# A transformer tower on one core: the multiplication by the spread sums gets a step for each batch, the last group norm a shorter chain and fill products

## The chip, the cores and the metric

The kernel runs on one core of a Trainium2 chip. The metric is the device time of one execution in microseconds (us), the median of three runs.

## The reference

Four batches of 512 tokens of width 256 pass through softmax attention with 16 heads, then a linear (retention) attention with a group norm over each head, then a low-rank feed-forward part. One class token stands ahead of the tokens in the second and third part.

```python
h = L0_tok(x)                         # softmax attention, 16 heads of 16, and w_out
h = concatenate([cls_tok, h])
h = h + L0_attn(layernorm(h))         # S = g*S + k v; y = S q; group norm; Wo
h = h + L0_ffn(layernorm(h))          # gelu(x U1 V1 + b1) U2 V2 + b2
...
mean = out.mean(axis=(1, 3), keepdims=True)      # in L0_attn: over tokens and the head's features
var = out.var(axis=(1, 3), keepdims=True)
out = (out - mean) * rsqrt(var + EPS)
out = out.reshape(B, L, D) * gn_weight + gn_bias
return out @ Wo.T
```

## The kernel before

The softmax attention of a batch is 64 steps; in each, TensorE makes a 128x512 tile of scores for the row maxima (read by VectorE, 23 steps ahead) and one for the exponentials (read by ScalarE), each with two PSUM banks in turn, and every fourth step four products with the values. All other work of the neighbouring batches is laid between the steps by tables that give each stage a step (`AT`, `AT_OPEN`, `AT_FIRST`, `AT_LAST`), and every engine goes through the same list in order. After the last step of the last batch comes the list `END`, which has no attention steps between its stages. For half of the heads the softmax sums are taken out of the attention's output by DMA, inverted (`OVER_LAG`), spread over the partitions by another DMA (the last of `MOVES`), and multiplied in by VectorE in the stage `NM`, at the step `NORMAL`. The group norm of the retention is the chain `Y0`/`Y1` (statistics of each feature), `GM` (product that gives the head's mean), `GV` (product that gives the head's variance), `GZ` (scaling, split into a high and a low part), `WO0`/`WO1` (product with the output weights).

Of the kernel before, what the change touches and what calls it, by code (L numbers as in the profile page):

```python
# [30 lines left out]
ALU = mybir.AluOpType  # L31
# [7 lines left out]
P = 128  # L39
# [31 lines left out]


AT = {
# [7 lines left out]
}  # L81
BESIDE = ("NM", "VT0", "CS", "CN", "XS", "SQ0", "SK0", "SQ1", "SK1", "LA", "SS", "GZ", "LB")
FRONT_STAGES = ("FQ0", "FK0", "FQ1", "FK1", "FV0", "FV1", "XS", "SQ0", "SK0", "SQ1", "SK1")


AT_OPEN = {
    "FQ0": 3, "FK0": 4, "FQ1": 5, "FK1": 7, "FV0": 8, "FV1": 16, "SQ0": 3, "SK0": 6, "SQ1": 15, "SK1": 16, "XS": 6,
}
AT_FIRST = {
    "FQ0": (-20, -19), "FK0": (-18, -16, -16), "FQ1": (-14, -13, -11), "FK1": (-10, -8), "FV0": (-7, -5, -4, -3),  # L90
    "FV1": (-4, -3, -2, -1), "SQ0": -14, "SK0": -12, "SQ1": -3, "SK1": -3,
}
END_FIRST = 4
END = [
    (B - 1, "VT0/0/2"), (B - 2, "U1/0/2 U1/1/2"), (B * NG - 1, "NR"), (B - 2, "H0"), (B - 1, "VT0/1/2 VT1"),
    (B - 2, "H1"), (B - 1, "OP0 OP1"), (B - 2, "H2 H3"), (B - 1, "LA"), (B - 2, "Q0 Q1 H4 H5"), (B - 1, "HT0"),
    (B - 2, "Q2 Q3"), (B - 1, "HT1 RQ0/0/2 RQ0/1/2 RK0 RK1 RV0/0/2 RV0/1/2 KT0 KT1 RV1 A00 A01"),
    (B - 1, "KV0/0/3 KV0/1/3 KV0/2/3 KV1 SS"), (B - 2, "Q4 Q5"), (B - 1, "A02 A03 RQ1 Y0/0/2 Y0/1/2"),
    (B - 2, "H6"), (B - 1, "A10 A11"), (B - 2, "H7"), (B - 1, "A12 A13 Y1"), (B - 2, "Q6"),
    (B - 1, "GM GV GZ WO0 WO1/0/2 WO1/1/2 LB"), (0, "CW"), (B - 2, "Q7"), (0, "CS"), (B - 1, "HU0/0/2 HU0/1/2 HU1"),  # L100
    (B - 2, "V0/0/2 V0/1/2"), (0, "CN"), (B - 1, "U1"), (B - 2, "V1"), (0, "CT"), (B - 1, "H0 H1 H2"), (0, "CU"),
    (B - 1, "H3 H4 H5"), (0, "CH"), (B - 1, "H6 H7 Q0 Q1 Q2 Q3 Q4 Q5 Q6 Q7"), (0, "CQ"), (B - 1, "V0 V1"),
    (0, "CV"),
]
AT_LAST = {
# [5 lines left out]
}  # L111

VECTOR_BEHIND = ("A10", "FK0", "FQ1", "FV0", "H1", "H2", "H4", "H7", "HU0", "HU1", "KV1", "Q0", "Q1", "Q2", "Q3", "Q5", "RQ0", "RV0", "SK0", "SQ1", "SS", "WO0", "Y1")
SCALAR_BEHIND = ("A02", "A10", "A12", "FK0", "KT0", "KV0", "LB", "OP0", "Q0", "Q4", "Q5", "Q6", "RQ0", "RQ1", "RV0", "SK0", "SQ0", "V1", "WO0", "WO1")

VALUES_FIRST, VALUES_BEHIND = (), (2, 6, 10)

PAIRS = ("VT", "HT", "HU")

CLS_START = {"C0": 28, "C1": 33, "C2": 36, "C3": 40, "C4": 44}  # L120
NR_LAG = 4


MOVED = NG // 2
OVER_LAG, NORMAL, MOVES = 7, 50, [0, 4, 9]
MT_EARLY = 6

REP = [27, 2]  # L130
V_COPY = [47, 0]
V_COPY_FIRST = [-47, -38]
REST_LOAD, CLASS_NORM = 5, 25
W_SPLIT = [-62, -62, -57, 29, 34, 34, 35, 37, 38, 42]
X_LOAD = 61
WARM, WARM_AGAIN = 9, 4


Piece = namedtuple("Piece", "at of")
# [3 lines left out]
def stages(it, in_pieces=False):  # L143
# [19 lines left out]
    for t in range(STEPS):  # L163
        step = STEPS * it + t
        if it == 0:
            for name, at in CLS_START.items():
                place(t, name, 0, at, t)
        n = (step - NR_LAG) // GS - 1
        if (step - NR_LAG) % GS == 0 and 0 <= n < B * NG and n % NG >= MOVED:
            out.append((t, "NR", n, WHOLE))  # L170
        if it >= 0 and t == NORMAL:
            out.append((t, "NM", it, WHOLE))
        table = AT_LAST if it == B - 1 else AT
        for name in table:
            front = name in FRONT_STAGES
            if name in AT_FIRST:
                place(t, name, 1, AT_FIRST[name], step)
            b = 1 if it < 0 and name == "XS" else it + 1 if front else it - 1
            if not 0 <= b < B or (front and b == 1 and it >= 0):
                continue  # L180
            if it >= 0 or name in AT_OPEN:
                place(t, name, b, (AT_OPEN if it < 0 else table)[name], t)
        if (step + MT_EARLY) % GS == 0 and 0 <= (step + MT_EARLY) // GS < B * NG:
            out.append((t, "MT", (step + MT_EARLY) // GS, WHOLE))
# [47 lines left out]
def vit_tower(nc, xt, front_weights, front, rest, weights, cls, out):  # L232
# [7 lines left out]
    with ExitStack() as ctx:  # L240
# [146 lines left out]
        def bank(key):  # L387
            return ps[use[key][0]]
# [151 lines left out]
        def _(pe):  # L540
# [14 lines left out]
                            last = mm(o, x[:, k, left], y[:, k, right], n + k == 0, n + k == len(pairs) + KC - 2)  # L555
                return last

            def tokens_out(key, lhs, weights, i, mine, low_ready=None):

                pairs = [(lhs[m], weights[n]) for m, n in ((0, 0), (0, 1), (1, 0))] if isinstance(lhs, list) else [(lhs, weights)]  # L560
                of = 2 * KC * len(pairs)
                for n, (x, y) in enumerate(pairs):
                    for a in range(2):
                        at = slice((2 * i + a) * P, (2 * i + a + 1) * P)
                        for k in range(KC):
                            count = 2 * KC * n + KC * a + k
                            if mine(count, of):
                                if n == len(pairs) - 1 and a == k == 0 and low_ready:
                                    low_ready()
                                last = mm(bank(key)[:, a * D:(a + 1) * D], x[:, k, at], y[:, k, :], count == 0,  # L570
                                          count == of - 1, True)
                if mine(of - 1, of):
                    inc_full(last, key)
# [36 lines left out]
            def stage(name, b, piece):  # L610
# [12 lines left out]
                if begin and (name[0] not in "AQ" or name == "Q0"):  # L623
                    wait_free(pe, key)
                o = bank(key)
                if name == "MT":
                    pe.wait_ge(max_done, GS * (b + 1))
                    pe.wait_ge(small_in, 16)
# [121 lines left out]
                    pe.wait_ge(g_mean, b + 1)  # L750
                    inc_full(mm(o[:, 0:KC], w("headmean"), gmv[:, :, 0], True, True), key)
                elif name == "GV":
                    pe.wait_ge(g_dev, b + 1)
                    inc_full(mm(o[:, 0:KC], w("headmean"), gd[:, :], True, True), key)
                elif name in ("WO0", "WO1"):
                    if begin and name == "WO0":
                        pe.wait_ge(z_high, KC * (b + 1))
                    tokens_out(key, z, rwo, int(name[2]), mine, lambda: pe.wait_ge(z_done, KC * (b + 1)))
                elif name == "U1":
                    if begin:  # L760
                        pe.wait_ge(t_high, highs["HU1", b])
# [269 lines left out]
        def _(dve):  # L1031
# [50 lines left out]
            def stage(name, b):  # L1082
# [115 lines left out]
                elif name in ("Y0", "Y1"):  # L1198
# [2 lines left out]
                    if b == 0 and ft == 0:  # L1201
                        wait_drained(dve, ("C4", 0))
                    if b:
                        dve.wait_ge(g_dev, b)
                        dve.wait_ge(z_done, KC * b)
                    vlink(nc.vector.tensor_copy(y[:, ft, S:S + 1], yc[:, ft:ft + 1]))
                    half = (S + 2) // 2
# [4 lines left out]
                    last = nc.vector.bn_aggr(gmv[:, ft, :], gst[:, ft, :, :].rearrange("p a b -> p (a b)"))  # L1212
                    if ft:
                        last.then_inc(g_mean, 1)
                    else:
                        vlink(last)
                elif name == "GM":
# [3 lines left out]
                    if b:  # L1221
                        dve.wait_ge(z_done, KC * b)
                        wait_full(dve, ("GV", b - 1))
                    inc_drained(nc.vector.tensor_scalar(gmu[:, :], bank(key)[:, 0:KC], -1.0, None, ALU.mult), key)
                    wait_drained(dve, key)
                    vlink(nc.vector.tensor_tensor(gvar[:, :], gmv[:, :, 0], gmu[:, :], ALU.add))
                    vlink(nc.vector.tensor_tensor(gvar[:, :], gvar[:, :], gvar[:, :], ALU.mult))
                    nc.vector.tensor_tensor(gd[:, :], gvar[:, :], gmv[:, :, 1], ALU.add).then_inc(g_dev, 1)
                elif name == "GV":
                    wait_full(dve, key)  # L1230
                    dve.wait_ge(g_dev, b + 1)
                    inc_drained(nc.vector.tensor_scalar(gvar[:, :], bank(key)[:, 0:KC], EPS, None, ALU.add), key)  # L1232
                elif name == "GZ":

                    dve.wait_ge(g_rstd, b + 1)
                    if b:
                        dve.wait_ge(z_high, KC * b)
                    vlink(nc.vector.tensor_tensor(gscale[:, :], grs[:, :], w("gnw"), ALU.mult))
# [261 lines left out]
```

## Time and profile before

| what | value |
|---|---|
| median of 3 runs (lowest to highest) | 449.52 us (448.66 to 449.93) |
| profiled execution: its own time, span | 450.54 us, 448.7 us |
| busy share of TensorE, VectorE, ScalarE, GpSimd | 93%, 72%, 56%, 19% |
| busy TensorE, VectorE from 410 to 420 us; granted clock | 3.58 us, 5.71 us; 0.82 |
| busy TensorE, VectorE from 420 to 430 us; granted clock | 8.77 us, 7.60 us; 0.84 |
| granted clock of the stretches of 50 us from 100 to 350 us | 1.00 |

The span is what the profile covers. The clock is the share of full speed that TensorE was granted. A busy TensorE is not TensorE at its peak, as matmuls overlap. In the rows below, a bracket tells how long the engine was idle before the instruction and what released it.

### The profile page before, as it was taken

Reading aid. Unit: us, or ns where it says so; the run is one execution under the profiler, and the core shown is the slowest. Engines: PE = TensorE matmul, PEld = TensorE weight load, DVE = VectorE, ACT = ScalarE, POOL = GpSimd, SP = SyncE. Lnnn points to the kernel's source line nnn. Section 1 sums busy time; section 2 is a strip of 40 time slices with the busy share of each in tenths; the row PEclk is TensorE's granted clock in tenths of the full one; section 3 lists DMA queues with packets and bytes.
Section 4 is the critical chain, followed back from the end, with each engine's and each line's share of the span. In section 5 each row is a group of like instructions: output and inputs, shape, how many; then the busy total and the mean of one; then the engine's idle time right before and its main releaser. Section 6 shows DMA issues by size and latency. Waiting matters only on the chain. (4 is left out here: it accounts for less than half of the span.)

```text
span 448.7 us, 7541 instructions
## 1 busy us (share of the span) xinstructions
PE 415.3 (93%) x2731; PEld 221.5 (49%) x2731; DVE 324.1 (72%) x684; ACT 250.8 (56%) x440; POOL 85.5 (19%) x88
## 2 busy tenths in 40 slices
PE   8899999899999988999999988998999898997697
PEld 3554233225665564325665464324575433585473
DVE  6788777789558996589558995589669844656662
ACT  4457768576663557676663557664363667412141
POOL 4472016114420012014420012011000011100120
PEclk9999989999999999999999999999999999999699
DMA  5727004233000502053000502042000020000011
GB/s 203 203 56 289 15 23 134 25 110 81 1 15 3 142 13 25 1 153 83 3 12 3 141 16 24 1 122 68 1 15 2 12 28 0 1 1 0 1 50 47
DMA packets 21821, 23.85 MB, mean 53 GB/s; under 512 B 5132, under 2 KB 19608, under 8 KB 21528
## 3 DMA queue, kind: packets, MB, share of 16 engines
q1 hardware_dynamic: 21784, 23.36, 18.9%
q8 instruction: 22, 0.36, 0.3%
q14 instruction: 15, 0.12, 0.1%
HBM read 6.31 MB, written 2.10 MB: 19 GB/s over the span
## 5 line engine op out<-in xcount | busy, mean ns | idle before, releaser
L1336 DVE TENSOR_REDUCE negmax<-mx_ps 128x1 f32<-128x512 f32 x256 | 165.7, 681 | 52.8 <-PE mx_ps L542 51.7
L1016 ACT ACTIVATE probs<-st_ps 128x512 f32<-128x512 f32 x256 | 146.2, 598 | 98.4 <-PE st_ps L542 96.8
L542 PE MATMUL mx_ps<-kr,qr 96*128 96x512 bf16 x256 | 99.4, 390 | 9.2 <-DVE negmax L1336 6.1
L542 PE MATMUL st_ps<-qr,kr 98*128 98x512 bf16 x256 | 97.5, 383 | 1.2 <-ACT probs L1016 0.7
L542 PEld LDWEIGHTS mx_ps<-kr,qr 96*128 96x128 bf16 x256 | 25.3, 99 | 98.8 <-DVE negmax L1336 71.3
L542 PE MATMUL pv_ps<-probs,vaug 128*32 128x512 f32 (+1 forms) x524 | 73.2, 603 | 0.0
L542 PEld LDWEIGHTS st_ps<-qr,kr 98*128 98x128 bf16 x256 | 25.0, 98 | 16.4 <-ACT probs L1016 8.4
L1424 POOL TENSOR_TENSOR grs<-gvar,mhalf 128x2 f32<-128x2 f32 x4 | 2.8, 690 | 119.4 <-DVE gvar L1232 119.4
L1393 POOL TENSOR_TENSOR vaug<-vstage,fpack 128x512 f32<-128x512 f32 x8 | 10.1, 1273 | 74.0 <-PE pv_ps L542 74.0
L542 PEld LDWEIGHTS pv_ps<-probs,vaug 128*32 128x32 f32 (+1 forms) x524 | 14.4, 110 | 17.9 <-issue 15.6
L1367 POOL TENSOR_TENSOR rstd<-rstd,mhalf 128x2 f32<-128x2 f32 x16 | 11.4, 710 | 53.9 <-DVE rstd L1072 53.9
L542 PE MATMUL ps<-hid 32*128 32x128 f32 (+1 forms) x228 | 18.7, 281 | 1.3 <-DVE qkf L1195 1.3
L542 PEld LDWEIGHTS ps<-hid 32*128 32x128 f32 (+1 forms) x228 | 16.2, 187 | 7.2 <-issue 4.2
L919 ACT ACTIVATE split<-ps,hbias 128x512 bf16<-128x512 f32 x16 | 11.1, 693 | 12.4 <-PE ps L542 11.9
L1026 ACT COPY oT<-pv_ps 128x512 f32<-128x512 f32 x16 | 9.4, 585 | 14.1 <-PE pv_ps L542 14.0
L1410 POOL TENSOR_TENSOR qkf<-qkf,split 128x512 f32<-128x512 f32 x12 | 13.9, 1160 | 16.2 <-ACT qkf L921 16.1
L1416 POOL TENSOR_TENSOR split<-qkf,split 128x512 bf16<-128x512 f32 x12 | 14.0, 1165 | 12.6 <-ACT split L926 12.3
L1155 DVE TENSOR_TENSOR hid<-ps,rpack 128x512 f32<-128x512 f32 x12 | 8.3, 688 | 7.8 <-PE ps L542 7.8
L987 ACT ACTIVATE hid<-ps,rpack 128x512 f32<-128x512 f32 x19 | 11.4, 698 | 3.2 <-PE ps L542 3.2
L542 PE MATMUL ps<-hid,rpack 128*32 128x512 f32 x96 | 13.0, 600 | 0.0
L1376 POOL TENSOR_TENSOR weights_low<-hid,weights_high 128x512 fp32r<-128x512 f32 (+2 forms) x8 | 10.7, 1338 | 11.3 <-ACT weights_high L1010 10.7
L542 PE MATMUL ps<-x_high,weights_high 128*128 128x512 f32 x30 | 12.0, 482 | 0.3 <-ACT x_high L950 0.3
(310 smaller groups left out, 708.9 us busy)
## 6 DMA issues: line engine op xcount, KB each, us to landing
qr<-split SPq DMA_DIRECT2D x48, 128.0 KB, 2.5
kr<-split SPq DMA_DIRECT2D x48, 128.0 KB, 2.4
hid<-weights SPq DMA_DIRECT2D x1, 1920.0 KB, 9.8
hn<-xt SPq DMA_DIRECT2D x3, 512.0 KB, 3.6
out_dram<-hn SPq DMA_DIRECT2D x6, 256.0 KB
rpack<-rest SPq DMA_DIRECT2D x1, 1223.0 KB, 5.8
moved<-oT SPq DMA_DIRECT2D x8, 128.0 KB, 2.6
sums<-rows SPq DMA_DIRECT2D x4, 256.0 KB
```

The source lines that it names most:

```text
L542: return nc.tensor.matmul(o, a, b, start=start, stop=stop, skip_group_check=check)
L919: nc.scalar.activation(split[:, i, 0, half, :], bank(key)[:, :], ACT.Identity, bias=hbias[:, i, half:half + 1], scale=0.5).then_inc(first_ ...
L987: inc_drained(nc.scalar.activation(tails[b].hid[:, f, :], bank(key)[:, :], ACT.Gelu_apprx_tanh, bias=w("b1")[:, f:f + 1]), key)
L1016: nc.scalar.activation(probs[:, kt % 2, j, :], st_ps[:, step % 2, :], ACT.Exp).then_inc(exp_done, 1)
L1026: nc.scalar.copy(oT[:, :], pv_ps[:, :]).then_inc(o_ready, 1)
L1155: inc_drained(nc.vector.tensor_tensor(dst[:, ft, :].rearrange("p (a n) -> p a n", a=QT), bank(key)[:, :].rearrange("p (a n) -> p a n", a=Q ...
L1336: nc.vector.tensor_reduce(negmax[:, n % 2, m % GS:m % GS + 1], mx_ps[:, m % 2, :], AX, ALU.max, negate=True).then_inc(max_done, 1)
L1367: nc.gpsimd.tensor_tensor(rstd[:, at], rstd[:, at], mhalf[:, at], ALU.pow).then_inc(ln_rstd, 1)
L1376: nc.gpsimd.tensor_tensor(low, whole(name), high, ALU.subtract).then_inc(w_low, 1)
L1393: nc.gpsimd.tensor_tensor(vaug[:, :, heads, 0:2 * HD:2], vstage[:, :, features].rearrange("p q (h d) -> p q h d", d=HD), bias, ALU.add)\
L1410: nc.gpsimd.tensor_tensor(qkf[:, i, :], qkf[:, i, :], split[:, i, 0, half, :], ALU.subtract).then_inc(qk_rest, 1)
L1416: nc.gpsimd.tensor_tensor(split[:, i, 2, half, :], qkf[:, i, :], split[:, i, 1, half, :], ALU.subtract).then_inc(qk_parts, 1)
```

## The change

`NORMAL` becomes a list with one step for each batch: 60, 52, 52, 54 in place of 50. The first two `MOVES` go from 0 and 4 to 2 and 5; the one that issues the spreading DMA stays at 9. In the last batch, `FILL` products, whose results are overwritten, are issued ahead of the `GM`, `GV` and first `WO0` products. In all batches the deviation from the mean is computed straight from PSUM, EPS is added ahead of time, the square and the addition are one instruction for each feature tile, and the negated mean is written after them. `WO0`, `WO1`, `OP0`, `OP1` and the value products take the first contraction tile of both token tiles ahead of the second; `WO0` starts when the first high tile is there. Nearly all tables of steps and the order of `END` are laid anew.

```diff
 AT = {
...
-    "RV0": (17, 18, 18, 18), "RK1": 15, "A00": 25, "Y0": 28, "KV0": 23, "RV1": (18, 19, 21), "A02": 26, "A03": 26,
...
+    "KT0": (20, 21), "RV0": (18, 18, 20), "KT1": 22, "RK1": (18, 18, 19), "Y0": 28, "KV0": 24, "A00": 25, "A02": 26,
...
 END = [
-    (B - 1, "VT0/0/2"), (B - 2, "U1/0/2 U1/1/2"), (B * NG - 1, "NR"), (B - 2, "H0"), (B - 1, "VT0/1/2 VT1"),
...
+    (B - 1, "VT0/0/4 VT0/1/4"), (B - 2, "U1"), (B - 1, "VT0/2/4"), (B * NG - 1, "NR"), (B - 2, "H0"),
...
+    (B - 1, "KV1 SS A02 A03"), (B - 2, "Q4"), (B - 1, "RQ1 Y0 A10 A11 A12/0/2 A12/1/2"), (B - 2, "H6 Q5"),
+    (B - 1, "A13"), (B - 2, "H7"), (B - 1, "Y1"), (B - 2, "Q6"), (B - 1, "GM GV GZ WO0 WO1 LB"), (0, "CW"),
...
 PAIRS = ("VT", "HT", "HU")
+FILL = {"GM": 4, "GV": 3, "WO0": 10}
...
-OVER_LAG, NORMAL, MOVES = 7, 50, [0, 4, 9]
+OVER_LAG, NORMAL, MOVES = 7, [60, 52, 52, 54], [2, 5, 9]
...
-REP = [27, 2]
-V_COPY = [47, 0]
+REP = [29, 6]
+V_COPY = [47, 1]
...
-        if it >= 0 and t == NORMAL:
+        if 0 <= it < B and t == NORMAL[it]:
             out.append((t, "NM", it, WHOLE))
...
-                    for a in range(2):
-                        at = slice((2 * i + a) * P, (2 * i + a + 1) * P)
-                        for k in range(KC):
-                            count = 2 * KC * n + KC * a + k
+                    for k in range(KC):
+                        for a in range(2):
+                            at = slice((2 * i + a) * P, (2 * i + a + 1) * P)
+                            count = 2 * KC * n + 2 * k + a
...
+                                if n == a == 0 and k == 1 and second_ready:
+                                    second_ready()
...
                 o = bank(key)
+                if begin and b == B - 1:
+                    for _ in range(FILL.get(name, 0)):
+                        mm(o, split[:, 0, 0, 0, 0:P], split[:, 0, 0, 0, :], True, True)
...
                 elif name == "GV":
-                    pe.wait_ge(g_dev, b + 1)
+                    pe.wait_ge(g_dev, KC * (b + 1))
...
                     if begin and name == "WO0":
-                        pe.wait_ge(z_high, KC * (b + 1))
-                    tokens_out(key, z, rwo, int(name[2]), mine, lambda: pe.wait_ge(z_done, KC * (b + 1)))
+                        pe.wait_ge(z_high, KC * b + 1)
+                    tokens_out(key, z, rwo, int(name[2]), mine, lambda: pe.wait_ge(z_done, KC * (b + 1)),
+                               lambda: pe.wait_ge(z_high, KC * (b + 1)))
...
                         last.then_inc(g_mean, 1)
+                        dve.wait_ge(g_mean, b + 1)
+                        vlink(nc.vector.tensor_scalar(gmv[:, :, 1], gmv[:, :, 1], EPS, None, ALU.add))
...
+                    vlink(nc.vector.tensor_tensor(gvar[:, :], gmv[:, :, 0], bank(key)[:, 0:KC], ALU.subtract))
+                    for ft in range(KC):
+                        nc.vector.scalar_tensor_tensor(out=gd[:, ft:ft + 1], in0=gvar[:, ft:ft + 1], scalar=gvar[:, ft:ft + 1],
+                                                       in1=gmv[:, ft, 1:2], op0=ALU.mult, op1=ALU.add).then_inc(g_dev, 1)
                     inc_drained(nc.vector.tensor_scalar(gmu[:, :], bank(key)[:, 0:KC], -1.0, None, ALU.mult), key)
-                    wait_drained(dve, key)
-                    vlink(nc.vector.tensor_tensor(gvar[:, :], gmv[:, :, 0], gmu[:, :], ALU.add))
-                    vlink(nc.vector.tensor_tensor(gvar[:, :], gvar[:, :], gvar[:, :], ALU.mult))
-                    nc.vector.tensor_tensor(gd[:, :], gvar[:, :], gmv[:, :, 1], ALU.add).then_inc(g_dev, 1)
```

## Rows read from the trace of the kernel before

**Rows 1.** Waits of VectorE: total us, times, longest us.
```profile
DVE moved L1117 <- DMA sums<-rows: 5.8, 2, 3.4
```

**Rows 2.** Timeline of 80 to 88 us: start, us, instruction, idle time before it.
```profile
85.24 0.69 DVE L1117 TENSOR_TENSOR moved<-moved,sums 128x512 f32<-128x512 f32 x1 [2.36 <-DMA sums<-rows]
...
86.59 0.39 PE L542 MATMUL mx_ps<-kr,qr 96*128 96x512 bf16 x1 [1.82 <-DVE negmax L1336]
```

**Rows 3.** Timeline of 405 to 449 us, in the last group norm.
```profile
415.19 0.16 DVE L1227 TENSOR_TENSOR gvar<-gvar 128x2 f32<-128x2 f32 x1
...
417.50 1.52 ACT L963 ACTIVATE z_high<-y,gshift,gscale 128x513 fp32r<-128x513 f32 x2 [4.45 <-DVE gshift L1240]
...
419.59 0.69 DVE L1249 TENSOR_TENSOR z_low<-z_full,z_high 128x513 fp32r<-128x513 f32 x1
...
421.01 1.05 PE L542 MATMUL mx_ps<-weights_high,z_low 128*128 128x256 f32 x4
...
423.41 0.63 PE L542 MATMUL mx_ps<-weights_high,z_low 128*128 128x256 f32 x4
```

More of the change, by code:

```diff
@@ L86 @@
 AT_OPEN = {
-    "FQ0": 3, "FK0": 4, "FQ1": 5, "FK1": 7, "FV0": 8, "FV1": 16, "SQ0": 3, "SK0": 6, "SQ1": 15, "SK1": 16, "XS": 6,
+    "FQ0": 3, "FK0": 4, "FQ1": 5, "FK1": 7, "FV0": 10, "FV1": 14, "SQ0": 3, "SK0": 9, "SQ1": 16, "SK1": 16, "XS": 5,
 }
 AT_FIRST = {
-    "FQ0": (-20, -19), "FK0": (-18, -16, -16), "FQ1": (-14, -13, -11), "FK1": (-10, -8), "FV0": (-7, -5, -4, -3),
-    "FV1": (-4, -3, -2, -1), "SQ0": -14, "SK0": -12, "SQ1": -3, "SK1": -3,
+    "FQ0": (-20, -20, -19), "FK0": (-17, -16, -15), "FQ1": (-14, -13, -12), "FK1": (-10, -9, -8),
+    "FV0": (-7, -5, -4, -3), "FV1": (-4, -3, -2, -1), "SQ0": -14, "SK0": -13, "SQ1": -7, "SK1": -5,
 }
@@ L94 @@
 END = [
-    (B - 1, "VT0/0/2"), (B - 2, "U1/0/2 U1/1/2"), (B * NG - 1, "NR"), (B - 2, "H0"), (B - 1, "VT0/1/2 VT1"),
[L96 to L103, printed above, removed]
+    (B - 1, "VT0/0/4 VT0/1/4"), (B - 2, "U1"), (B - 1, "VT0/2/4"), (B * NG - 1, "NR"), (B - 2, "H0"),
+    (B - 1, "VT0/3/4 VT1"), (B - 2, "H1"), (B - 1, "OP0 OP1/0/2 OP1/1/2 LA"), (B - 2, "H2 H3 Q0 Q1 H4 H5"),
@@ new lines @@
+    (B - 1, "HT0"), (B - 2, "Q2 Q3"), (B - 1, "HT1 RQ0 RK0 RK1/0/2 RK1/1/2 RV0 KT0 KT1 RV1 A00 A01 KV0"),
+    (B - 1, "KV1 SS A02 A03"), (B - 2, "Q4"), (B - 1, "RQ1 Y0 A10 A11 A12/0/2 A12/1/2"), (B - 2, "H6 Q5"),
+    (B - 1, "A13"), (B - 2, "H7"), (B - 1, "Y1"), (B - 2, "Q6"), (B - 1, "GM GV GZ WO0 WO1 LB"), (0, "CW"),
+    (B - 2, "Q7"), (0, "CS"), (B - 1, "HU0 HU1"), (B - 2, "V0/0/2 V0/1/2"), (0, "CN"), (B - 1, "U1"), (B - 2, "V1"),
+    (0, "CT"), (B - 1, "H0 H1 H2"), (0, "CU"), (B - 1, "H3 H4 H5 H6"), (0, "CH"),
@@ L104 @@
+    (B - 1, "H7 Q0 Q1 Q2 Q3 Q4 Q5 Q6 Q7"), (0, "CQ"), (B - 1, "V0 V1"), (0, "CV"),
 ]
 AT_LAST = {
[5 rows of a table removed]
-}
-VECTOR_BEHIND = ("A10", "FK0", "FQ1", "FV0", "H1", "H2", "H4", "H7", "HU0", "HU1", "KV1", "Q0", "Q1", "Q2", "Q3", "Q5", "RQ0", "RV0", "SK0", "SQ1", "SS", "WO0", "Y1")
-SCALAR_BEHIND = ("A02", "A10", "A12", "FK0", "KT0", "KV0", "LB", "OP0", "Q0", "Q4", "Q5", "Q6", "RQ0", "RQ1", "RV0", "SK0", "SQ0", "V1", "WO0", "WO1")
[4 rows of a table added]
+}
+VECTOR_BEHIND = ("A10", "FK0", "FQ1", "FV0", "H1", "H2", "H4", "H5", "H6", "HU0", "HU1", "KT1", "KV1", "Q0", "Q1", "Q2", "Q3", "Q5", "Q7", "RK0", "RQ0", "RV0", "SK1", "SQ0", "SQ1", "SS", "XS", "Y1")
@@ L116 @@
+SCALAR_BEHIND = ("A01", "A11", "A12", "FK0", "KT0", "KV0", "LB", "OP0", "Q0", "Q4", "Q5", "RK0", "RQ0", "RQ1", "RV0", "SK0", "SQ0", "V1", "WO0")
 VALUES_FIRST, VALUES_BEHIND = (), (2, 6, 10)
 PAIRS = ("VT", "HT", "HU")
+FILL = {"GM": 4, "GV": 3, "WO0": 10}
 CLS_START = {"C0": 28, "C1": 33, "C2": 36, "C3": 40, "C4": 44}
@@ L124 @@
 MOVED = NG // 2
-OVER_LAG, NORMAL, MOVES = 7, 50, [0, 4, 9]
+OVER_LAG, NORMAL, MOVES = 7, [60, 52, 52, 54], [2, 5, 9]
 MT_EARLY = 6
-REP = [27, 2]
-V_COPY = [47, 0]
-V_COPY_FIRST = [-47, -38]
+REP = [29, 6]
+V_COPY = [47, 1]
+V_COPY_FIRST = [-50, -40]
 REST_LOAD, CLASS_NORM = 5, 25
-W_SPLIT = [-62, -62, -57, 29, 34, 34, 35, 37, 38, 42]
-X_LOAD = 61
-WARM, WARM_AGAIN = 9, 4
+W_SPLIT = [-62, -62, -57, 29, 32, 34, 34, 38, 40, 42]
+X_LOAD = 59
+WARM, WARM_AGAIN = 9, 6
 Piece = namedtuple("Piece", "at of")
@@ L556, in product, with tokens_out @@
                 return last
-            def tokens_out(key, lhs, weights, i, mine, low_ready=None):
+            def tokens_out(key, lhs, weights, i, mine, low_ready=None, second_ready=None):
                 pairs = [(lhs[m], weights[n]) for m, n in ((0, 0), (0, 1), (1, 0))] if isinstance(lhs, list) else [(lhs, weights)]
@@ L1203, in stage @@
                     if b:
-                        dve.wait_ge(g_dev, b)
+                        dve.wait_ge(g_dev, KC * b)
                         dve.wait_ge(z_done, KC * b)
@@ L1223, in stage @@
                         wait_full(dve, ("GV", b - 1))
+                    vlink(nc.vector.tensor_tensor(gvar[:, :], gmv[:, :, 0], bank(key)[:, 0:KC], ALU.subtract))
+                    for ft in range(KC):
+                        nc.vector.scalar_tensor_tensor(out=gd[:, ft:ft + 1], in0=gvar[:, ft:ft + 1], scalar=gvar[:, ft:ft + 1],
+                                                       in1=gmv[:, ft, 1:2], op0=ALU.mult, op1=ALU.add).then_inc(g_dev, 1)
                     inc_drained(nc.vector.tensor_scalar(gmu[:, :], bank(key)[:, 0:KC], -1.0, None, ALU.mult), key)
-                    wait_drained(dve, key)
-                    vlink(nc.vector.tensor_tensor(gvar[:, :], gmv[:, :, 0], gmu[:, :], ALU.add))
-                    vlink(nc.vector.tensor_tensor(gvar[:, :], gvar[:, :], gvar[:, :], ALU.mult))
-                    nc.vector.tensor_tensor(gd[:, :], gvar[:, :], gmv[:, :, 1], ALU.add).then_inc(g_dev, 1)
                 elif name == "GV":
                     wait_full(dve, key)
-                    dve.wait_ge(g_dev, b + 1)
-                    inc_drained(nc.vector.tensor_scalar(gvar[:, :], bank(key)[:, 0:KC], EPS, None, ALU.add), key)
+                    dve.wait_ge(g_dev, KC * (b + 1))
+                    inc_drained(nc.vector.tensor_copy(gvar[:, :], bank(key)[:, 0:KC]), key)
                 elif name == "GZ":
                     dve.wait_ge(g_rstd, b + 1)
+                    wait_drained(dve, ("GM", b))
                     if b:
```

21 rows, old and new, of tables (AT, AT_LAST) are left out of this document.

## The prediction

> In the attention steps TensorE, VectorE and ScalarE are tied by two score banks each, so a wait of VectorE for anything outside the steps soon stops all three. The multiplication by the spread sums is such a wait: it stood 5.8 us in two batches, 3.4 us at the longest [rows 1]. In the first batch VectorE stood 2.36 us and TensorE, with no maximum taken, 1.82 us [rows 2], so about three quarters of the wait reaches the path. The new steps are two to ten later, and the DMA's issue step is unchanged; both waits should vanish. That is 1.8 us for the first and, by the same share, 2.6 us for the longer one: 4.4 us.
>
> At the end the chain is serial. Four products of the first output half with the low part start at 421.01 and last 1.05, those of the second half 0.63 [rows 3]; the granted clock of this stretch is 0.82 to 0.84, part of it at the lower level. If the fill products hold the clock and the first product starts after one of two high tiles (1.52 us for both), the high products are done when the low tile comes at 420.28, and the first half ends near 420.9 instead of 422.06: 1.15 us. The shorter chain saves one instruction of 0.16 us and its hand-over [rows 3], 0.2 us. Together 1.3 us, all on the path.
>
> The sum is 5.7 us. The steps laid anew move work without removing any; I count them as zero, uncertain by 3 us, and take back 1.2 us because VectorE has other work where the multiplication now stands.
>
> The strongest way to the other side is that the new layout makes VectorE or ScalarE late in several batches while the fill products, run at the lower clock, delay the variance and output products: about 452 us.
>
> I predict 445.0 us, 8 times in 10 between 441.5 and 448.8, with chances of 0.80 for faster, 0.11 for no change and 0.09 for slower.

## The result and the profile after

The changed kernel took 444.16 us (median of 13 executions, 442.12 to 446.96) beside 448.78 us for the kernel before (13 executions, 447.84 to 450.49). The ratio is 0.9898 with a 95% interval of 0.9869 to 0.9927, so it is 4.6 us faster. Its profiled execution took 442.75 us, with a span of 440.9 us against 448.7.

The first fence has the waits of VectorE for the spread sums in the changed kernel (total us, times, longest us), the line that answers to [rows 1], and then the multiplication of the first batch on the timeline, which answers to [rows 2].

```profile
DVE moved L1122 <- DMA sums<-rows: 0.5, 1, 0.5
```
```profile
87.85 0.68 DVE L1122 TENSOR_TENSOR moved<-moved,sums 128x512 f32<-128x512 f32 x1
88.45 1.28 DVE L1344 TENSOR_REDUCE negmax<-mx_ps 128x1 f32<-128x512 f32 x2
```

There is no bracket: VectorE no longer stands there. What that gave is read between two copies of the attention output, which come once for each group of four heads. The timelines of ScalarE, first of the kernel before and then of the changed one, show the third and fourth copy.

```profile
83.41 0.58 ACT L1026 COPY oT<-pv_ps 128x512 f32<-128x512 f32 x1 [0.43 <-PE pv_ps L542]
...
98.97 0.59 ACT L1026 COPY oT<-pv_ps 128x512 f32<-128x512 f32 x1 [0.43 <-PE pv_ps L542]
```
```profile
79.55 0.59 ACT L1031 COPY oT<-pv_ps 128x512 f32<-128x512 f32 x1 [0.43 <-PE pv_ps L541]
...
92.97 0.59 ACT L1031 COPY oT<-pv_ps 128x512 f32<-128x512 f32 x1 [0.43 <-PE pv_ps L541]
```

The stretch fell from 15.56 to 13.42 us, by 2.14. Taken over the whole span, with the same marks in both traces (`y` is the output of the retention, ahead of its group norm):

| stretch | before, us | after, us | difference, us |
|---|---|---|---|
| start to the 3rd copy | 83.41 | 79.55 | 3.86 |
| 3rd to 4th copy | 15.56 | 13.42 | 2.14 |
| 4th to 16th copy | 279.49 | 279.11 | 0.38 |
| 16th copy to the last copy into y | 33.99 | 33.96 | 0.03 |
| last copy into y to the end | 36.25 | 34.86 | 1.39 |

These add up to the 7.8 us between the two spans, which is more than the 4.6 us between the medians. The first row is why: some 3 us of it are granted clock. Here are windows from 20 to 24 and from 60 to 64 us, before and then after. In these lines, and in all windows below, the columns are the stretch, its length, the busy time and number of instructions of TensorE, its weight loads, VectorE, ScalarE and GpSimd, then the granted clock, the share of the DMA engines and GB/s.

```profile
20.00:24.00 4.00, 3.92 (x11) 2.44 (x11) 2.00 (x5) 0.54 (x1) 3.50 (x3) 0.57 0.76 206
60.00:64.00 4.00, 4.00 (x18) 1.08 (x18) 2.38 (x5) 2.30 (x4) 1.27 (x1) 0.67 0.03 6
```
```profile
20.00:24.00 4.00, 3.92 (x18) 2.11 (x16) 3.54 (x6) 1.30 (x3) 3.92 (x4) 1.00 0.75 205
60.00:64.00 4.00, 3.88 (x28) 1.76 (x24) 2.74 (x5) 3.06 (x8) 1.81 (x3) 1.00 0.35 91
```

Ahead of the 3rd copy TensorE ran twice for some time at the lower of its two levels (1.2 against 2.4 GHz; 1.00 is the upper) in the profiled execution of before, in that of after not at all: 18 matmuls against 28 from 60 to 64 us. Another 0.74 us of the row lies ahead of the first row maximum (at 18.73 us before, 17.99 after), and is no gain of the change: it came at 17.94 us in the kernel with the fill products alone, whose program is that of before up to there. The number of such early stretches differs between executions of one and the same kernel, so the two profiles show a larger difference than the medians.

In the last group norm the lines that answer to [rows 3] are these:

```profile
410.81 1.52 ACT L968 ACTIVATE z_high<-y,gshift,gscale 128x513 fp32r<-128x513 f32 x2 [4.18 <-DVE gshift L1248]
...
412.90 0.69 DVE L1257 TENSOR_TENSOR z_low<-z_full,z_high 128x513 fp32r<-128x513 f32 x1
...
413.65 0.75 PE L541 MATMUL mx_ps<-weights_high,z_low 128*128 128x256 f32 x4 [0.30 <-DVE z_low L1257]
...
415.19 0.63 PE L541 MATMUL mx_ps<-weights_high,z_low 128*128 128x256 f32 x4
```

The first half's products with the low part now take 0.75 us instead of 1.05, and they wait for VectorE, not for TensorE's own earlier products. The table's last row is read from the last copy into `y`, before and after; to the end it is 448.7 - 412.45 = 36.25 us and 440.9 - 406.04 = 34.86 us:

```profile
412.45 0.59 ACT L983 COPY y<-pv_ps 128x512 f32<-128x512 f32 x1 [2.51 <-PE pv_ps L542]
```
```profile
406.04 0.59 ACT L988 COPY y<-pv_ps 128x512 f32<-128x512 f32 x1 [1.52 <-PE pv_ps L541]
```

### The profile page after: what moved, and what is told of

Its sections match the earlier page's. It is cut to its first block and busy times, and to the rows that moved or that the text cites. A ratio compares the mean times of both kernels' runs of the same rounds, so it can differ in the third digit from the quotient of the medians.

```text
span 440.9 us, 7584 instructions
## 1 busy us (share of the span) xinstructions
PE 415.0 (94%) x2750; PEld 219.5 (50%) x2750; DVE 325.0 (74%) x688; ACT 250.5 (57%) x440; POOL 85.6 (19%) x88
## 5 line engine op out<-in xcount | busy, mean ns | idle before, releaser
L541 PE MATMUL pv_ps<-probs,vaug 128*32 128x512 f32 (+1 forms) x524 | 72.3, 596 | 0.0
L541 PE MATMUL ps<-hid,rpack 128*32 128x512 f32 x96 | 14.0, 600 | 0.0
L1152 DVE TENSOR_TENSOR hT_low<-ps,hT_high 128x512 fp32r<-128x512 f32 x12 | 7.7, 678 | 6.5 <-ACT hT_high L955 6.5
```

The lines of the kernel that those rows point to most:

```text
L541: return nc.tensor.matmul(o, a, b, start=start, stop=stop, skip_group_check=check)
L1152: inc_drained(nc.vector.tensor_tensor(low[:, ft, :], bank(key)[:, :], high[:, ft, :], ALU.subtract), key)
```

## The experiments

All ratios are to the kernel before, run on the same chip. Theory A: the multiplication's wait in the first batch and the clock are what the change gains by. Theory B is the prediction's: three quarters of the waits of both batches.

### The steps of the multiplication and of the first two DMAs alone

```diff
-OVER_LAG, NORMAL, MOVES = 7, 50, [0, 4, 9]
+OVER_LAG, NORMAL, MOVES = 7, [60, 52, 52, 54], [2, 5, 9]
...
```

> The kernel before with only the multiplication's steps and the first two DMA steps of the change. Theory A (the gain of the change is mainly granted clock, and only the first batch's wait was on the path): between the 3rd and the 4th copy of the attention output the stretch gets 2.1 us shorter (15.6 us before, 13.4 us after the change); the last batch's wait of 3.40 us goes too but gives nothing, as the last row maximum is already taken and the time from the 15th to the 16th copy is 11.7 us with and without it. About 2 us less than before. Theory B (the prediction: three quarters of both waits): 4.4 us less than before. The granted clock stays as in the kernel before under both.

Measured: 446.19 us against 448.86, ratio 0.9941 (0.9917 to 0.9964). From the 3rd to the 4th copy it took 13.42 us, from the 15th to the 16th 11.72 us as before. ScalarE's 15th and 16th copy, before and in this kernel:

```profile
366.74 0.58 ACT L1026 COPY oT<-pv_ps 128x512 f32<-128x512 f32 x1 [0.43 <-PE pv_ps L542]
...
378.46 0.58 ACT L1026 COPY oT<-pv_ps 128x512 f32<-128x512 f32 x1 [1.82 <-PE pv_ps L542]
```
```profile
364.59 0.59 ACT L1026 COPY oT<-pv_ps 128x512 f32<-128x512 f32 x1 [0.43 <-PE pv_ps L542]
...
376.31 0.59 ACT L1026 COPY oT<-pv_ps 128x512 f32<-128x512 f32 x1 [1.82 <-PE pv_ps L542]
```

The last batch's wait fell from 3.40 to 0.92 us, and the next wait of VectorE grew. The timelines of VectorE, before (with its last row maxima) and in this kernel:

```profile
358.07 1.28 DVE L1336 TENSOR_REDUCE negmax<-mx_ps 128x1 f32<-128x512 f32 x2
...
369.76 0.69 DVE L1117 TENSOR_TENSOR moved<-moved,sums 128x512 f32<-128x512 f32 x1 [3.40 <-DMA sums<-rows]
...
374.60 1.29 DVE L1147 TENSOR_TENSOR hT_low<-ps,hT_high 128x512 fp32r<-128x512 f32 x2 [2.23 <-ACT hT_high L950]
```
```profile
367.62 0.87 DVE L1117 TENSOR_TENSOR moved<-moved,sums 128x512 f32<-128x512 f32 x1 [0.92 <-DMA sums<-rows]
...
372.45 1.29 DVE L1147 TENSOR_TENSOR hT_low<-ps,hT_high 128x512 fp32r<-128x512 f32 x2 [3.95 <-ACT hT_high L950]
```

`hT_low` comes 2.15 us earlier in this kernel, which is what the first batch had already given. The last batch's wait gave nothing. The trace shows Theory A's 2.14 us; the interval of the ratio holds 2 us and excludes 4.4.

### The multiplication of the first batch alone

```diff
-OVER_LAG, NORMAL, MOVES = 7, 50, [0, 4, 9]
+OVER_LAG, NORMAL, MOVES = 7, [60, 50, 50, 50], [0, 4, 9]
...
```

> The kernel before with the multiplication moved in the first batch alone, from step 50 to 60; the other batches and all DMA steps as before. Theory A (only the first batch's wait was on the path): the same gain as with the steps of all batches and of the DMAs moved: 13.4 us in place of 15.6 us between the 3rd and the 4th copy of the attention output, nothing elsewhere although the last batch's wait of about 3.4 us is still there; about 2.1 us less than before. Theory B (three quarters of each wait): 1.8 us less, so 2.6 us short of what all batches together give (4.4 us).

Measured: 446.85 us against 448.71, ratio 0.9947 (0.9921 to 0.9972), 13.42 us from the 3rd to the 4th copy:

```profile
83.30 0.59 ACT L1026 COPY oT<-pv_ps 128x512 f32<-128x512 f32 x1 [0.43 <-PE pv_ps L542]
...
96.72 0.59 ACT L1026 COPY oT<-pv_ps 128x512 f32<-128x512 f32 x1 [0.43 <-PE pv_ps L542]
```

The last batch's wait was still there:

```profile
367.14 0.69 DVE L1117 TENSOR_TENSOR moved<-moved,sums 128x512 f32<-128x512 f32 x1 [2.98 <-DMA sums<-rows]
```

One number, in one batch, gives all that the new steps of the multiplication and the DMAs give together. Theory B falls for the last batch.

### The code of the last group norm alone, with the old tables

All parts of the diff outside the tables, with `FILL`; in the tables only what is shown.

```diff
+FILL = {"GM": 4, "GV": 3, "WO0": 10}
...
+                            count = 2 * KC * n + 2 * k + a
...
+                        pe.wait_ge(z_high, KC * b + 1)
...
+                    vlink(nc.vector.tensor_tensor(gvar[:, :], gmv[:, :, 0], bank(key)[:, 0:KC], ALU.subtract))
```

> The kernel before, all tables of steps kept, with only the code of the last group norm: fill products, the shorter chain, the early start and the order of the output products. Theory A: the clock of the last group norm stays at its upper level (0.50 from 417 to 422 us before) and from the last copy into y to the end of the span it takes 34.9 us in place of 36.3 us: 1.4 us less than before, nothing elsewhere. Theory B: 1.3 us less by the same route. Rival C: the fill products stand in the way of the small products and the gain is under 0.5 us without the new steps.

Measured: 447.61 us against 448.86, ratio 0.9974 (0.9949 to 0.9999). The clock stayed at 1.00 in the last group norm and the tail took 447.2 - 412.30 = 34.90 us. The new order of `END` is not needed for this gain.

### The fill products alone

```diff
+FILL = {"GM": 4, "GV": 3, "WO0": 10}
...
+                if begin and b == B - 1:
+                    for _ in range(FILL.get(name, 0)):
+                        mm(o, split[:, 0, 0, 0, 0:P], split[:, 0, 0, 0, :], True, True)
```

> The kernel before with only the 17 fill products; the old chain, order and start of the output products stay. Theory A (the tail's gain is the clock that the fill products hold): the clock stays at its upper level from 416 to 423 us and from the last copy into y to the end it takes 35.0 to 35.4 us, against 36.3 us before and 34.9 us with chain and early start as well. Theory C (the shorter chain or the early start is what gives): 35.8 us or more.

Measured: 449.21 us against 448.71, ratio 0.9994 (0.9972 to 1.0017). In the profiled execution the tail took 445.7 - 410.67 = 35.03 us. Windows of the kernel before and of this one in the last group norm:

```profile
416.00:418.00 2.00, 0.04 (x1) 0.00 (x0) 1.04 (x5) 0.51 (x1) 0.69 (x1) 0.59 0.00 0
418.00:420.00 2.00, 0.84 (x4) 0.87 (x5) 1.74 (x4) 1.02 (x2) 0.00 (x0) 0.50 0.00 0
420.00:422.00 2.00, 2.00 (x11) 2.00 (x11) 0.28 (x1) 0.00 (x0) 0.39 (x2) 0.50 0.00 0
```
```profile
416.00:418.00 2.00, 1.15 (x9) 0.84 (x8) 1.74 (x4) 1.11 (x2) 0.00 (x0) 1.00 0.00 0
418.00:420.00 2.00, 1.94 (x17) 1.73 (x16) 1.13 (x3) 0.00 (x0) 0.40 (x2) 1.00 0.00 0
```

Beside the kernel before, the fill products make 1.22 of the 1.39 us of the tail; chain and early start add 0.13 (34.90 us in the kernel above). The kernel before had the shortest of the tails without fill products, though: with the old chain the traces of the three other kernels without them, which change nothing at the end, have 36.77, 36.83 and 37.09 us, so 1.2 to 2.1 us is nearer to what the fill products give there. But the median did not move. Most executions of this kernel had a mean granted clock over the span of 0.992 or less, although the tail of its trace has no low stretch, so more was lost early: those at 0.996 took 447.0 to 447.5 us, those at 0.992 took 448.9 to 449.5.

### The changed kernel without fill products

```diff
-FILL = {"GM": 4, "GV": 3, "WO0": 10}
+FILL = {}
```

> The changed kernel without the 17 fill products. Theory A: TensorE idles between the small products of the last group norm, the clock falls there to its lower level as before the change, the output products run at about 0.21 us each in place of 0.11, and from the last copy into y to the end it takes 0.7 to 1.3 us longer than the 34.9 us of the changed kernel. Rival C: the fill products only fill idle time and the 1.4 us came from the shorter chain and the early start alone: within 0.3 us of the changed kernel in that stretch.

Measured: 443.51 us (6 executions) against 448.86, ratio 0.9888 (0.9855 to 0.9921). The tail of its profiled execution took 442.5 - 406.25 = 36.25 us, 1.39 longer than with them and as long as before the change:

```profile
412.00:414.00 2.00, 1.89 (x8) 1.77 (x9) 1.84 (x3) 0.67 (x1) 0.00 (x0) 0.50 0.00 0
414.00:416.00 2.00, 2.00 (x11) 2.00 (x11) 0.70 (x2) 0.00 (x0) 0.40 (x2) 0.50 0.00 0
416.00:418.00 2.00, 2.00 (x11) 1.75 (x10) 1.33 (x6) 0.00 (x0) 0.69 (x1) 0.50 0.00 0
```

The tail got longer by a little more than the 0.7 to 1.3 us that were expected. The median, again, is no worse than with the fill products: five of the six executions had a mean clock of 0.992 or more, and 0.992 is what this trace has with the low stretch of its tail and no early one.

### Six products ahead of the first scores in place of four

```diff
-WARM, WARM_AGAIN = 9, 4
+WARM, WARM_AGAIN = 9, 6
```

> The kernel before with six products in place of four ahead of the first scores, nothing else. Theory A: the two products more bridge part of the idle time ahead of 18 us, the clock does not fall at 21 us (0.61 and 0.54 from 20 to 24 us before), and the first copy of the attention output comes about 1.7 us earlier. Rival D: whether the clock falls at 21 us is not set by these products (it falls here too, or it falls in some executions of either kernel): no difference in the median beyond 0.5 us.

Measured: 448.66 us against 448.86, ratio 0.9993 (0.9978 to 1.0008). The profiled execution had the upper clock from 20 to 24 us and reached the 1st copy 2.16 us earlier (0.53 of it ahead of the first row maximum), but the low stretch came later, from the idle time of the multiplication's wait on:

```profile
20.00:24.00 4.00, 3.92 (x19) 2.27 (x17) 3.35 (x6) 1.33 (x3) 4.00 (x4) 1.00 0.75 204
60.00:64.00 4.00, 3.87 (x32) 1.75 (x24) 2.87 (x6) 2.98 (x7) 0.87 (x2) 1.00 0.30 76
84.00:88.00 4.00, 4.00 (x15) 0.81 (x14) 2.57 (x5) 1.63 (x3) 0.00 (x0) 0.57 0.00 0
```

The stretch from the 3rd to the 4th copy took 17.15 us here. The two products more are worth nothing that can be measured, as rival D had it.

## Why the prediction was right, and where it was wrong

The prediction gave 445.0 us (441.5 to 448.8), 4.5 us less than before. Measured were 444.16 us, 4.6 us less. The sum came out right although one of its large terms was wrong, and that the other terms made up for it was luck.

- **The main cause.** In the first batch VectorE stood 2.36 us for the DMA of the spread sums, ahead of its multiplication, while row maxima were still due; with two PSUM banks for the maxima, TensorE and ScalarE stopped too. This was predicted, with 1.8 us. It is 2.14 us: between the two copies of the attention output around it (there is one for each group of four heads, 16 in all) the time fell from 15.56 to 13.42 us, and a kernel with nothing but this batch's multiplication ten steps later took 0.9947 (0.9921 to 0.9972) of the time before. It was sized a little low because only TensorE's own idle time of 1.82 us was counted. In some executions the wait cost more: in the traces of two other kernels that have it (two products more ahead of the first scores; the new code of the last group norm on the old tables) the clock fell within three microseconds of its end (0.50 from 85 to 87 us), and the same stretch took 17.15 and 16.96 us. In all four traces without the wait the clock stayed at 1.00 there and the stretch took 13.41 or 13.42 us.
- **The step that failed: the last batch's wait.** VectorE stood 3.40 us there, and the prediction counted 2.6 us by the first batch's share. It gave nothing. With that wait cut to 0.92 us, VectorE's next wait, for the high part of the transposed hidden state, grew from 2.23 to 3.95 us, and the time between the 15th and 16th copy of the attention output stayed at 11.72 us. The row maxima run 23 steps ahead; before the change the last of them ended at 359.35 us, seven microseconds before this wait began. So the attention steps no longer waited for VectorE there. The same instruction with the same releaser was on the path in one batch and off it in another.
- **The tail of the last group norm** was predicted at 1.3 us and took 1.39 us less in the profiled executions (36.25 to 34.86 us from the last copy into `y`, the retention's output, to the end). Nearly all of it is the clock: before, TensorE did almost nothing from 416 to 419 us and then ran its output products at half clock, 0.50 from 418 to 422 us; with the fill products alone it stayed at 1.00 and the tail took 35.03 us. The shorter chain and the early start add 0.13 us with the fill products (34.90 us on the old tables). Without them the tail took 36.25 us, as before: all products of both halves then run at the lower level, and the second half ends as late as before. One trace does not show that they add nothing, as the tail with the old chain and no fill products took from 36.25 to 37.09 us in four traces.
- **What the tail is worth in the median is open.** The code of the last group norm on the old tables gave 0.9974 (0.9949 to 0.9999), the fill products alone 0.9994 (0.9972 to 1.0017), and the changed kernel without them 0.9888 (0.9855 to 0.9921), no worse than the 0.9898 with them. Executions with fill products seem to have had more low stretches early on: 18 of 37 had a mean clock of 0.992 or less, with no low stretch in the tail of any of the three kernels' traces, while of those without fill products, whose tail alone takes about 0.008 from it, 20 of 94 had 0.985 or less. Whether the fill products bring that about, or it was chance, no run here settles. Where about one early low stretch was lost in either kernel, the gain is there: with the fill products alone the four executions at a mean clock of 0.996 had a median of 447.3 us, and the 15 of the kernel before on that chip at 0.989 had 448.5.
- **The new layout** was counted as nothing, and 1.2 us were taken back for VectorE's other work at the new steps. That loss did not appear: from the 4th to the 16th copy the new tables are 0.38 us shorter (0.2 to 0.7 us over all pairs of traces). From the first row maximum to the 3rd copy they are as long as an execution of the old tables that had no low stretch until then, that with two products more ahead of the first scores (61.56 against 61.60 us). The new order of the closing list gave nothing: the time from the 16th copy to the last copy into `y` was 33.96 and 33.93 us with it, and 33.94 to 33.99 without.
- **The early clock** was not in the sum. In the profiled execution of before, low stretches near 21 and 62 us cost about 1.6 us (32.72 us from the first row maximum to the 1st copy, against 31.09 in an execution of the old tables at the upper clock) and 1.4 us (16.81 us from the 1st to the 2nd copy, against 15.39 in the changed kernel); the changed kernel's had none. As this differs between executions it makes the two traces differ by 7.8 us where the medians differ by 4.6. Two more products ahead of the first scores did not change it in the median (0.9993, 0.9978 to 1.0008).

So of the 4.6 us, about 2.1 us is one wait in one batch, shown by two kernels and by the traces. The rest, some 2.5 us, is made of the layout (about 0.4 us in the traces), the tail (1.4 us between the two traces) and the clock early on and behind that wait; how the medians divide it is not settled. The 2.6 us of the last batch that were not there are close to what the needless deduction of 1.2 us, the layout, the low size of the first wait and the clock make up.

## What to carry to other kernels

Before a wait of an engine is counted, look up what other engines still need from it at that time: a share read in one stage holds only while the same look-ahead work is running, and the next wait of the same engine tells whether the time merely moves. Move what waits for a DMA behind the DMA by the measured landing, in that place alone; one step of one batch did here what four batches and two DMA steps were set for. Compare kernels of this length over several executions and with their mean clock, as a single pair of profiles overstated the gain by 3 us.

## What the runs showed of the hardware

Programs that are the same up to this time dropped TensorE's clock at different places. The kernel before and that with only the first batch's multiplication moved fell near 21 and again near 62 us; the kernel with fill products alone, which differs from the one before only in its last 40 us, fell near 21 us and ran at 1.00 from 60 to 66 us. The windows of the second and of the third of these kernels:

```profile
62.00:64.00 2.00, 2.00 (x9) 0.18 (x6) 0.38 (x1) 0.55 (x1) 0.56 (x1) 0.50 0.00 0
```
```profile
62.00:64.00 2.00, 1.87 (x13) 0.92 (x10) 1.42 (x3) 1.11 (x3) 0.02 (x1) 1.00 0.00 0
```

The Trainium skill, "TensorE: Matmul & The Clock Gate", Part 1: The HAM clock gate, says that the gate's watch runs free and does not start anew with a kernel, so that the place of a change shifts from run to run. The traces here agree in that such a fall comes in one execution and not in another; the watch itself is not seen in them.

What a low stretch costs depends on what TensorE has to do in it. Near 62 us, in the kernel before, the windows of 1 us from 61 to 65 us had a clock of 0.69, 0.50, 0.50 and 0.60, so 1.7 us of full clock were lost, and the stretch between the 1st and 2nd copy took 16.81 us where it took 15.39 without: 1.4 us. In the tail of the same execution 3.4 us of full clock were lost (0.68 from 416 us, 0.50 from 417 to 423, 0.90 to 424), in part while TensorE had nothing to do, and the tail was 1.2 us longer than with the fill products alone. In the changed kernel the executions at a mean clock of 1.000 took 442.1 to 442.9 us and those at 0.988 took 446.6 to 447.0: the clock's fall in a few places costs nearly as much as the whole change gives.
